# An eight-layer attention kernel: opening merged into the layers, its loads and constants reordered, routing and one table load moved

## The chip, the cores and the metric

The kernel runs on all 8 cores of one Trainium2 chip. The cores don't talk to one another. The metric is the device time in microseconds of the slowest core, as the median of several executions. A core has five engines, each with its own instruction stream: PE (TensorE), which multiplies matrices; DVE (VectorE), ACT (ScalarE) and POOL (GpSimd), which work element by element; and SP (SyncE), which here only issues DMAs.

## The reference

Two sequences of 1024 tokens with 128 features (`x`) go through eight layers. All sums over tokens run over the whole sequence, which is what ties the tokens together.

```python
xn = _layernorm(x)
s = xn
for i in range(8):
    Q = elu(s @ Wq[i] + bq[i]) + 1          # 16 heads x 64 = 1024 columns
    Kf = elu(s @ Wk[i] + bk[i]) + 1
    V = s @ Wv[i] + bv[i]
    KV, sumK = sum(Kf * V, axis=tokens), sum(Kf, axis=tokens)
    att = Q * KV / (Q * sumK + 1e-06)
    y = gelu(att @ Wo[i] + bo[i])
    s = _layer_norm(y + s, ...)
    h = gelu(gelu(s @ W1[i] + b1[i]) @ W2[i] + b2[i])    # 512 wide
    s = _layer_norm(h + s, ...)
g = silu(experts(xn))                        # 32 experts, 4 of them per token, and a shared one
return x + s * g
```

The weights of the experts per token come from a softmax of `xn @ gw + gb`, from which 4 of 8 groups and in them 4 of 32 experts are picked. The kernel calls this the routing.

## The kernel before

**Tiling.** Features lie on the 128 partitions, tokens along the columns. A core computes all 1024 tokens of one sequence in two halves of 512 columns, a and b, through seven layers; in the last layer, and for the experts, only the 256 tokens of which it writes the result. An item of a projection is one block of 128 output columns (0 to 7) for one half: three matmuls in an fp32r form, upper part times upper part and the two cross terms, so every weight and every state is first split into an upper and a lower part (`w_h`, `w_l`, `state_h`, `state_l`). Exponential, the maximum, the logarithm and the tanh that stands for the division follow on ACT and DVE.

**Order.** The order in which each engine does its items is written out by hand, one string per engine, for layers 0 to 6 (`PE_ORDER`, `ACT_ORDER`, `DVE_ORDER`, `POOL_ORDER`) and for the last layer (`PE_LAST` and so on). `bias_y`, `norm1_a`, `sum2_a` and the like in the text are such items; the letter behind it is the half. An item with a minus belongs to the layer before. PE's results go to eight PSUM banks; `wait_bank` makes an item wait until the item before it in its bank was read.

**The opening.** It is a block of its own (`nc.Block()`, lines 147 to 335), and the layers are a second one (from line 410). All engines go through the end of the first block before any begins the second. In the opening x is loaded in two halves (four blocks of 128 tokens each) by SP; ACT's queue loads `table_f` (the biases of the projections), the value weights, `table_g` and the first feed-forward weights. DVE takes mean and variance, ACT guesses 1/sqrt by a logarithm and an exponential (`guess_rstd`), DVE improves the guess and normalises (`xn`), PE transposes the eight blocks into `turn_ps0` and `turn_ps1`, ACT and DVE make `state_h`, `state_l` and `state` of them. POOL makes the constants (`ident`, `average`, `ones` and so on) and the lower parts of the key weights. PE then computes the logits of the routing, and DVE takes their maximum away.

**Routing.** DVE's 35 small steps of the routing (line 931, `def route`) are put between its items, two ahead of each, from a fixed item on. What sets the start and what is in them:

```python
                    routing_on = routing_on or kind == "scale_wo" and b == 1
                    if routing_on:
                        for _ in range(2):
                            next(next_of, None)
```

ACT takes the exponential of the logits (`prob`) ahead of the item lnc:0 of layer 0.

**Tables.** ACT holds one set of functions at a time: `EXP_LN` (exponential, logarithm) or `GELU` (gelu and tanh). `use(name)`, line 803, loads the other set where an item needs it; square and copy are in both, so they need none.

## Time and profile before

| | us |
|---|---|
| median of 3 runs | 600.31 (600.23 to 601.48) |
| the profiled execution | 600.22 |
| its span, first to last instruction of the slowest core | 598.5 |
| spans of the eight cores | 595.9 to 598.5 |
| busy: PE, ACT, DVE, POOL | 546.4, 519.2, 499.5, 78.1 |
| mean granted clock of TensorE on each core | 0.995 to 0.997 |

The profile is of one execution, and all times of instructions come from its slowest core, number 7. A time ahead of an instruction counts from the start of the span. The 1.7 us between the execution's own time and its span lie ahead of the first and behind the last instruction. Busy times overlap, so they don't add up.

### The profile page before, as it was taken

What the parts mean: (1) busy time and instruction counts of PE and PEld (TensorE: products, weight loads), DVE (VectorE), ACT (ScalarE), POOL (GpSimd) and SP (SyncE); (2) the same over time, 40 slices, a digit from 0 to 9 for tenths busy, and PEclk for the clock granted to TensorE, in tenths of its full rate; (3) what the DMA queues carried; (4) which work ended last, traced back from release to release, by engine and by line L of the source; (5) the groups of instructions that cost most, each with busy time, mean ns of one, the idle gap of its engine ahead of it and who ended that gap; (6) DMA issues with size and microseconds to landing.
All of it is one profiled execution on the core that took longest, in us unless ns stands there. A gap on an engine that the chain in (4) does not pass through costs nothing.

```text
span 598.5 us, 7367 instructions; the slowest of 8 cores (595.9 to 598.5 us)
## 1 busy us (share of the span) xinstructions
PE 546.4 (91%) x1922; PEld 351.7 (59%) x1922; DVE 499.5 (83%) x1297; ACT 519.2 (87%) x795; POOL 78.1 (13%) x148
## 2 busy tenths in 40 slices
PE   1799888999989999899998999989999899999993
PEld 0587344774547745477465774657645576456872
DVE  4799778996699958999589995899958999589952
ACT  3589889899998999979999899988999889997674
POOL 2400104001050010400103001030011300113000
PEclk9999999999999999999999999999999999999998
DMA  5370003101014010410004100051000500030000
GB/s 172 85 241 16 20 1 100 43 0 35 1 50 122 1 35 2 108 60 4 32 1 119 49 15 21 1 133 36 16 19 2 135 34 0 1 120 18 2 1 10
DMA packets 16378, 27.79 MB, mean 46 GB/s; under 512 B 2320, under 2 KB 5840, under 8 KB 16080
## 3 DMA queue, kind: packets, MB, share of 16 engines
q1 hardware_dynamic: 15616, 26.39, 15.0%
q10 hardware_dynamic: 720, 0.93, 0.5%
q8 instruction: 16, 0.26, 0.2%
q14 instruction: 26, 0.21, 0.1%
HBM read 27.14 MB, written 0.16 MB: 46 GB/s over the span
## 4 chain that ended last, share of the span: by engine, by line
DVE 41%; PE 32%; issue 13%; ACT 10%; DVEq 0%; ACTq 0%
PE bank L707 13%; DVE phi_k L1000 9%; DVE query L1021 7%; DVE phi_k L1009 6%; DVE query L1015 4%; ACT L805 3%; PE bank L681 2%; PE bank L756 2%; ACT query L845 2%; PE bank L685 2%; PE bank L682 2%; PE bank L767 2%; PE bank L750 2%; DVE state L1149 2%; PE bank L746 1%
## 5 line engine op out<-in xcount | busy, mean ns | idle before, releaser
L707 PE MATMUL bank<-query,wo_scaled 128*128 128x512 f32 (+1 forms) x240 | 107.6, 584 | 3.9 <-issue 1.9
L818 ACT ACTIVATE phi_k<-bank,bias_k_steps 128x512 int32<-128x512 f32 x128 | 87.4, 692 | 26.9 <-PE bank L685 26.5
L805 ACT ACT_TABLE_LOAD x76 | 97.5, 1283 | 1.3
L1000 DVE SCALAR_TENSOR_TENSOR phi_k<-bank,bias_k,phi_k 128x512 f32<-128x512 f32 x128 | 93.8, 745 | 2.7 <-ACT phi_k L818 2.7
L825 ACT ACTIVATE query<-bank,table_f 128x512 f32<-128x512 f32 (+1 forms) x120 | 79.1, 674 | 13.0 <-PE bank L685 12.4
L1021 DVE SCALAR_TENSOR_TENSOR query<-bank,bias_q,query 128x512 f32<-128x512 f32 (+1 forms) x120 | 85.6, 727 | 0.2
L1009 DVE CUSTOM_DVE_ANT_0 phi_k<-phi_k,bank 128x512 f32<-128x512 f32 x128 | 84.8, 682 | 0.0
L707 PEld LDWEIGHTS bank<-query,wo_scaled 128*128 128x128 f32 x240 | 44.1, 190 | 52.6 <-issue 38.0
L845 ACT ACTIVATE query<-query,half_ln_c 128x512 f32<-128x512 f32 (+1 forms) x120 | 74.3, 695 | 0.4 <-DVE half_ln_c L1036 0.3
L830 ACT ACTIVATE query<-query 128x512 f32<-128x512 f32 (+1 forms) x120 | 70.3, 615 | 1.9 <-DVE query L1021 1.8
L681 PE MATMUL bank<-state_h,wk_h 128*128 128x512 f32 x128 | 52.9, 413 | 11.2 <-DVE state_h L1168 6.1
L889 POOL TENSOR_TENSOR wv_l<-raw_v,wv_h 128x128 fp32r<-128x128 f32 x64 | 36.3, 600 | 164.7 <-DVE wv_h L1185 159.3
L1149 DVE SCALAR_TENSOR_TENSOR mid<-bank,table_g,y 128x512 f32<-128x512 f32 (+1 forms) x15 | 11.0, 733 | 50.9 <-ACT y L883 50.9
L756 PE MATMUL bank<-hidden,ff 128*128 128x512 f32 (+1 forms) x120 | 53.4, 578 | 0.0
L681 PE MATMUL bank<-state_h,wq_h 128*128 128x512 f32 (+1 forms) x120 | 47.8, 399 | 5.2 <-ACT y L878 5.2
L685 PE MATMUL bank<-state_l,wk_h 128*128 128x512 f32 x128 | 51.6, 403 | 0.9
L681 PE MATMUL bank<-state_h,wv_h 128*128 128x512 f32 x128 | 51.8, 404 | 0.6
L682 PE MATMUL bank<-state_h,wk_l 128*128 128x512 f32 x128 | 50.8, 397 | 0.0
L1015 DVE TENSOR_SCALAR query<-query 128x512 int32<-128x512 f32 (+1 forms) x120 | 49.6, 414 | 1.1 <-ACT query L825 1.1
L685 PE MATMUL bank<-state_l,wv_h 128*128 128x512 f32 x128 | 50.6, 395 | 0.0
L682 PE MATMUL bank<-state_h,wv_l 128*128 128x512 f32 x128 | 50.4, 394 | 0.0
L682 PE MATMUL bank<-state_h,wq_l 128*128 128x512 f32 (+1 forms) x120 | 47.2, 394 | 0.0
(176 smaller groups left out, 964.6 us busy)
## 6 DMA issues: line engine op xcount, KB each, us to landing
raw_k<-in_wqkv SPq DMA_DIRECT2D x16, 256.0 KB, 6.2
raw_q<-in_wqkv SPq DMA_DIRECT2D x16, 256.0 KB, 7.5
wo<-in_wo SPq DMA_DIRECT2D x16, 256.0 KB, 2.9
raw_v<-in_wqkv SPq DMA_DIRECT2D x14, 256.0 KB, 6.9
w<-in_w SPq DMA_DIRECT2D x1, 2176.0 KB, 14.3
ff<-in_ff SPq DMA_DIRECT2D x8, 256.0 KB, 6.7
spread<-weight_columns SPq DMA_DIRECT2D x10, 192.0 KB, 4.9
up<-in_ff SPq DMA_DIRECT2D x7, 256.0 KB, 3.1
```

The lines of the kernel that those rows point to most:

```text
L681: pe.matmul(o, w_h[m][g][:, cols], state_h[:, at], start=True, stop=False)
L682: pe.matmul(o, w_l[m][g][:, cols], state_h[:, at], start=False, stop=False)
L685: pe.matmul(o, w_h[m][g][:, cols], state_l[:, at], start=False, stop=True).then_inc(ready, 1)
L707: pe.matmul(bank_of(kind, 0, h)[:, 0:n], wg[:, b, :], query[u % RING_Q][:, 0:n], start=(b == 0), stop=(b == CB - 1)).then_inc(out_done[h], 1)
L805: sc.preload_act_table_set(name)
L818: sc.activation(phi_k[u % RING_K][:, :].bitcast(I32), bank_of("k", b, h)[:, :], ACT.Exp, scale=1.0 / K_STEPS, bias=bias_k_steps[:, layer, ...
L825: sc.activation(query[u % RING_Q][:, 0:n], bank_of("q", b, h)[:, 0:n], ACT.Exp, scale=1.0 / Q_STEPS, bias=table_f[:, layer, 0, b:b + 1]).t ...
L845: sc.activation(query[u % RING_Q][:, 0:n], query[u % RING_Q][:, 0:n], ACT.Tanh, scale=0.5, bias=half_c[:, b:b + 1]).then_inc(tanh_done, 1)
L1000: v.scalar_tensor_tensor(out=place, in0=bank_of("k", b, h)[:, :], scalar=bias_k1[:, layer, b:b + 1], in1=place.bitcast(I32), op0=ALU.add, ...
L1009: v.tensor_tensor_reduce(place[:, :], place[:, :], bank_of("v", b, h)[:, :], 1.0, 0.0, ALU.mult, ALU.add, part_kv[:, h, b:b + 1]).then_inc ...
L1015: v.tensor_scalar(place.bitcast(I32), place, 1.0, Q_STEPS, ALU.min, ALU.mult)\
L1021: v.scalar_tensor_tensor(out=place, in0=bank_of("q", b, h)[:, 0:n], scalar=bias_q1[:, layer, b:b + 1], in1=place.bitcast(I32), op0=ALU.add ...
```

## The change

It has five parts.

1. **One block.** The code of the opening stands ahead of the loops over items in the one block that is left. The two banks for the transposes are those that layers fill last for the first time (`TURN_A`, `TURN_B`: banks 6 and 3), and the items that fill them first wait for what is read from them. x and xn lie in the space of the experts' weights `w13`, whose load now waits until the transposes are done and x's own tokens are copied (by POOL, was DVE). x comes from the host laid out so that a partition's part of a half is one stretch of 2 KB, where it was four of 512 B.
2. **Loads.** ACT's queue loads `table_f` alone; SP loads x, keys, queries, values, `table_g`, `up` and the small ones, in that order.
3. **Opening steps in other places.** DVE: second query weights and the second `state_l` between its items of layer 0. ACT: both `state_h` ahead of the second key weights, four copies between its items of layer 0. The logits are computed by PE ahead of its item const of layer 0, and their five steps on DVE stand behind bias_y of layer 0.
4. **Multiplications of a constant.** PE multiplies `average` by `average` into bank 3, ten times ahead of the first transpose and four times between the two halves; nothing reads the result.
5. **Routing and a table.** The routing steps begin behind norm1_a; the exponential `prob` stands ahead of ln_var1_a. In the last layer `EXP_LN` is loaded ahead of square1 and square2 instead of behind them.

```diff
+            WARM = (10, 4)
...
-            @block.sync
-            def _(sp):
...
-                sc.dma_start(table_f[:, :, :, :], t["table_f"]).then_inc(tables_in, 16)
-                for g in range(2):
-                    load_projection(sc, 0, 2, g)
-                sc.dma_start(table_g[:, :, :], t["table_g"]).then_inc(tables_in, 16)
-                load_up(sc, 0)
...
+                for k in range(2):
+                    sp.dma_start(x[:, k * TB // 2:(k + 1) * TB // 2, :], x_tokens[:, k * TB // 2:(k + 1) * TB // 2, :])\
+                        .then_inc(x_in[k], 16)
+                for m in (1, 0, 2):
+                    for g in range(2):
+                        load_projection(sp, 0, m, g)
+                sp.dma_start(table_g[:, :, :], t["table_g"]).then_inc(table_g_in, 16)
+                load_up(sp, 0)
...
+                sp.wait_ge(turned, 2)
+                sp.wait_ge(x_own_kept, 1)
                 sp.dma_start(w13[:, :, :, :], t["w13"]).then_inc(w13_in, 16)
...
+                split_centres()
+                statistics(0)
+                bias_tables()
+                statistics(1)
+                normalise(0)
+                normalise(1)
+                state_lower_part(0)
+                split_query_weights(0)
+                late_opening = {3: (split_query_weights, 1), 6: (state_lower_part, 1)}
...
-                    routing_on = routing_on or kind == "scale_wo" and b == 1
+                    if logits_next:
+                        for _ in range(LOGIT_STEPS):
+                            next(next_of)
                     if routing_on:
                         for _ in range(2):
                             next(next_of, None)
+                    logits_next = (kind, layer) == ("bias_y", 0)
+                    routing_on = routing_on or (kind, h) == ("norm1", 0)
...
+                guess_rstd(0)
+                upper_key_weights(0)
+                guess_rstd(1)
+                state_upper_part(0)
+                state_upper_part(1)
+                upper_key_weights(1)
+                upper_value_weights(0)
...
+                late_opening = {2: (state_copy, 0), 3: (own_copy,), 4: (upper_value_weights, 1), 6: (state_copy, 1)}
...
+                    elif kind in ("square1", "square2") and layer == LAST:
+                        use(EXP_LN)
...
+                def keep_busy(times):
+
+                    for _ in range(times):
+                        pe.matmul(idle_ps[:, 0:P], average[:, :], average[:, :], start=True, stop=True)
+
+                pe.wait_ge(consts, CONSTANTS)
+                keep_busy(WARM[0])
+                for k in range(2):
+                    for block_ in range(TB // 2):
+                        pe.wait_ge(opened, mark[f"normed{k * TB // 2 + block_}"])
+                        ins = pe.transpose(turn_ps[k][:, block_ * P:(block_ + 1) * P], xn[:, k * TB // 2 + block_, :], ident[:, :])
+                    ins.then_inc(turned, 1)
+                    if k == 0:
+                        keep_busy(WARM[1])
```

**ACT, the opening.** Before, from behind the second root to the first exponential of layer 0 (`wk_h1` is the upper part of the second key weights, `phi_k0` the first item of keys; the branches are the ends and the beginning of blocks):

```order
L271 ACTIVATE wk_h1<-raw_k1 128x512
L272 ACTIVATE raw_k1<-raw_k1 128x512
L280 ACTIVATE state_h<-turn_ps0 128x512
L276 ACTIVATE wv_h0<-raw_v0 128x512
L280 ACTIVATE state_h<-turn_ps1 128x512
L284 ACTIVATE state<-turn_ps0 128x512
L293 ACTIVATE x_own_t<-turn_ps0 128x256
L276 ACTIVATE wv_h1<-raw_v1 128x512
L284 ACTIVATE state<-turn_ps1 128x512
L129 UNCONDITIONAL_BRANCH
L799 UNCONDITIONAL_BRANCH
L818 ACTIVATE phi_k0<-bank7,bias_k_steps 128x512
```

And now, from the second root (the first two rows) on; bank 6 and bank 3 are the old `turn_ps0` and `turn_ps1`:

```order
L906 ACTIVATE ln_var_x<-var 128x4
L908 ACTIVATE rstd<-ln_var_x 128x4
L921 ACTIVATE state_h<-bank6 128x512
L921 ACTIVATE state_h<-bank3 128x512
L912 ACTIVATE wk_h1<-raw_k1 128x512
L913 ACTIVATE raw_k1<-raw_k1 128x512
L917 ACTIVATE wv_h0<-raw_v0 128x512
L957 ACTIVATE phi_k0<-bank7,bias_k_steps 128x512
L964 ACTIVATE query0<-bank5,table_f 128x512
L925 ACTIVATE state<-bank6 128x512
L964 ACTIVATE query1<-bank0,table_f 128x512
L928 ACTIVATE x_own_t<-bank6 128x256
```

Both `state_h` now stand ahead of the second key weights, and `phi_k0` comes after one value copy instead of behind five other instructions and the blocks' ends; four of these stand between the queries.

**DVE, the end of layer 0's attention.** Before, behind the second `wo_scaled` (line 931 and, in the changed kernel, line 514 are the routing's steps; names in them are its buffers):

```order
L1061 TENSOR_TENSOR wo_scaled<-wo1,half_mean_v 128x512
L931 TENSOR_TENSOR prob<-prob,tot 128x64
L931 TENSOR_TENSOR hi2<-prob 128x32
L1021 SCALAR_TENSOR_TENSOR query13<-bank0,bias_q1,query13 128x512
L931 TENSOR_TENSOR lo2<-prob 128x32
L931 TENSOR_TENSOR first<-hi2 128x16
L1021 SCALAR_TENSOR_TENSOR query14<-bank3,bias_q1,query14 128x512
L931 TENSOR_TENSOR second<-hi2 128x16
L931 TENSOR_TENSOR lo2<-lo2 128x16
L1021 SCALAR_TENSOR_TENSOR query15<-bank4,bias_q1,query15 128x512
L931 TENSOR_TENSOR second<-second,lo2 128x16
L931 TENSOR_TENSOR score<-first,second 128x16
```

And now the same place:

```order
L736 TENSOR_TENSOR wo_scaled<-wo1,half_mean_v 128x512
L696 SCALAR_TENSOR_TENSOR query13<-bank0,bias_q1,query13 128x512
L696 SCALAR_TENSOR_TENSOR query14<-bank3,bias_q1,query14 128x512
L696 SCALAR_TENSOR_TENSOR query15<-bank4,bias_q1,query15 128x512
L870 TENSOR_SCALAR wq_h0<-raw_q0 128x512
L870 TENSOR_SCALAR wk_h0<-raw_k0 128x512
L749 TENSOR_SCALAR bias_y<-bank3,table_g 128x1
L514 TENSOR_TENSOR logits<-bank3,gb 128x64
L514 TENSOR_REDUCE most<-logits 128x2
L514 TENSOR_TENSOR logits<-logits,most 128x64
L514 TENSOR_SCALAR half_b1<-b13 128x17
L514 TENSOR_SCALAR half_sb2<-sb2 128x1
```

No routing step is left between the queries; the five steps of the logits stand behind `bias_y`.

**DVE, the feed-forward stage of layer 0.** Before, from norm1_b (`mid`) on to the last split of weights:

```order
L1149 SCALAR_TENSOR_TENSOR mid<-bank4,table_g,y 128x512
L1157 TENSOR_SCALAR y_h<-mid,table_g 128x512
L1161 SCALAR_TENSOR_TENSOR y_l<-mid,table_g,y_h 128x512
L1115 SCALAR_TENSOR_TENSOR y<-mid,table_g,y 128x512
L1197 SCALAR_TENSOR_TENSOR wq_l1<-raw_q1,wq_h1 128x512
L1191 TENSOR_SCALAR wk_h1<-raw_k1 128x512
L1185 CAST wv_h0<-raw_v0 128x512
L1197 SCALAR_TENSOR_TENSOR wk_l0<-raw_k0,wk_h0 128x512
L1185 CAST wv_h1<-raw_v1 128x512
L1180 CAST up_h<-up 128x512
L1197 SCALAR_TENSOR_TENSOR wk_l1<-raw_k1,wk_h1 128x512
```

And now, from norm1_b on:

```order
L828 SCALAR_TENSOR_TENSOR mid<-bank4,table_g,y 128x512
L514 TENSOR_TENSOR masked<-masked,drop 128x64
L514 MAX best<-masked 128x8
L836 TENSOR_SCALAR y_h<-mid,table_g 128x512
L514 MAX best<-masked 128x8
L514 TENSOR_TENSOR more<-masked,best 128x64
L840 SCALAR_TENSOR_TENSOR y_l<-mid,table_g,y_h 128x512
L514 TENSOR_TENSOR tie0<-masked,best 128x2x32
L514 TENSOR_TENSOR cw<-masked,best 128x64
L794 SCALAR_TENSOR_TENSOR y<-mid,table_g,y 128x512
L514 TENSOR_REDUCE col<-more 128x2
L514 TENSOR_SCALAR col<-col 128x2
```

Between the same four items there are now four pairs of routing steps, and nine more steps follow, two ahead of each of the weight splits, until `cw<-cw,prob`. In the last layer (the diff shows it) ACT's ACT_TABLE_LOAD stands ahead of the square, at both norms.

## Rows read from the trace of the kernel before

**Rows 1.** The page: span, chain by engine, groups (busy us, mean ns, idle before)
```profile
span 598.5 us, 7367 instructions; the slowest of 8 cores (595.9 to 598.5 us)
...
DVE 41%; PE 32%; issue 13%; ACT 10%; DVEq 0%; ACTq 0%
...
L805 ACT ACT_TABLE_LOAD x76 | 97.5, 1283 | 1.3
...
L889 POOL TENSOR_TENSOR wv_l<-raw_v,wv_h 128x128 fp32r<-128x128 f32 x64 | 36.3, 600 | 164.7 <-DVE wv_h L1185 159.3
```

**Rows 2.** Timeline, opening: start, us, engine, line, op, count, [idle before <-releaser]
```profile
8.54 0.87 DVE L190 BATCH_NORM_STATS2 parts<-x 128x6 f32<-128x128 f32 x4 [2.99 <-DMA x<-in_x]
...
9.86 0.17 DVE L196 TENSOR_SCALAR var<-moments 128x4 f32<-128x4 f32 x1
...
10.96 0.63 ACT L271 ACTIVATE wk_h<-raw_k 128x512 fp32r<-128x512 f32 x1 [4.93 <-DMA raw_k<-in_wqkv]
...
13.53 1.69 DVE L208 TENSOR_SCALAR xn<-x,moments,rstd 128x128 f32<-128x128 f32 x4
...
20.94 0.77 PE L681 MATMUL bank<-state_h,wk_h 128*128 128x512 f32 x1 [1.77 <-PEq L129]
...
22.59 0.69 ACT L818 ACTIVATE phi_k<-bank,bias_k_steps 128x512 int32<-128x512 f32 x1 [2.84 <-PE bank L685]
...
23.32 0.75 DVE L1000 SCALAR_TENSOR_TENSOR phi_k<-bank,bias_k,phi_k 128x512 f32<-128x512 f32 x1 [2.70 <-ACT phi_k L818]
```

**Rows 3.** Windows: stretch, us, busy PE PEld DVE ACT POOL, PEclk, DMA, GB/s
```profile
2.00:13.00 11.00, 1.16 (x4) 0.73 (x4) 4.83 (x27) 3.70 (x9) 1.11 (x5) 1.00 0.77 227
23.32:28.84 5.52, 5.52 (x18) 4.37 (x17) 4.37 (x8) 3.47 (x6) 3.47 (x8) 1.00 0.54 120
30.00:42.00 12.00, 12.00 (x53) 9.65 (x52) 12.00 (x33) 10.04 (x19) 0.00 (x0) 1.00 0.94 293
```

**Rows 4.** Timeline of TensorE's matmuls, first projections of layer 0
```profile
26.62 0.53 PE L682 MATMUL bank<-state_h,wq_l 128*128 128x512 f32 x1
...
28.38 0.40 PE L685 MATMUL bank<-state_l,wq_h 128*128 128x512 f32 x1
```

**Rows 5.** Groups of the opening block (0 to 20.9 us)
```profile
L215 DVE SCALAR_TENSOR_TENSOR wq_l<-raw_q,wq_h 128x512 fp32r<-128x512 f32 x2 | 1.4, 692 | 0.1
...
L213 DVE TENSOR_SCALAR wq_h<-raw_q 128x512 fp32r<-128x512 f32 x2 | 0.8, 418 | 0.0
```

**Rows 6.** Windows: first of eleven tanh to gelu_y_a, layers 0, 1
```profile
54.87:69.82 14.95, 12.91 (x35) 5.83 (x33) 14.54 (x50) 13.09 (x19) 2.50 (x3) 1.00 0.11 36
131.58:144.40 12.82, 12.28 (x36) 5.93 (x35) 11.71 (x34) 12.76 (x19) 2.53 (x3) 1.00 0.12 41
```

**Rows 7.** Windows, routing steps alone (line 931): us, VectorE busy (count), clock, DMA
```profile
76.70:83.70 7.00, 3.22 (x15) 1.00 0.00 0
```

**Rows 8.** Timeline of VectorE, layer 0: attention's end and feed-forward stage
```profile
63.35 1.23 DVE L931 TENSOR_TENSOR hi<-prob 128x32 f32<-128x32 f32 x1
...
86.06 0.75 DVE L1149 SCALAR_TENSOR_TENSOR mid<-bank,table_g,y 128x512 f32<-128x512 f32 x1 [2.29 <-ACT y L883]
...
88.53 0.75 DVE L1115 SCALAR_TENSOR_TENSOR y<-mid,table_g,y 128x512 f32<-128x512 f32 x1 [0.41 <-ACT y L868]
...
95.04 0.75 DVE L1149 SCALAR_TENSOR_TENSOR state<-bank,table_g,y 128x512 f32<-128x512 f32 x1 [1.83 <-ACT y L883]
```

**Rows 9.** Timeline of the last layer's two norms, all engines
```profile
580.73 0.38 ACT L873 ACTIVATE y<-bank 128x256 f32<-128x256 f32 x1 [1.37 <-PE bank L726]
...
581.39 0.59 PE L738 MATMUL bank<-y,average 128*128 128x256 f32 x2
...
582.43 0.47 ACT L878 ACTIVATE y<-bank,ln_eps 128x256 f32<-128x256 f32 x1
...
590.43 0.67 PE L738 MATMUL bank<-y,average 128*128 128x256 f32 x2 [0.56 <-ACT y L873]
591.60 0.47 ACT L878 ACTIVATE y<-bank,ln_eps 128x256 f32<-128x256 f32 x1
```

839 lines of the change are left out of this document (421 added, 418 removed).

## The prediction

> **What bounds the kernel now.** The page comes first: its chain of waits puts 41% of the span on VectorE, 32% on TensorE and 10% on ScalarE, over a span of 598.5 us [rows 1]; the rest of the 600.22 us of this execution (1.7 us) lies around the span. So three engines hand work to one another, and an edit is worth what it shortens in the stage where it stands. There are four such places: the opening, the end of layer 0's attention, layer 0's feed-forward stage, and the last layer.
>
> In the timeline of the opening [rows 2] the reader is to see four things. VectorE waited 2.99 us for the second half of x, until 8.54. ScalarE waited 4.93 us for the first key weights, until 10.96. The second half was normalised only after that, because ScalarE takes its root behind the key weights. And the first projection starts at 20.94, after the whole opening block is done, so that VectorE's first item of layer 0 runs at 23.32.
>
> **Opening, the loads.** Now 256 KB each of values v0 and v1 travel beside x and the keys on ScalarE's queue. The opening moved 227 GB/s, and SyncE's queue alone, later, 293 [rows 3]. After the change only x (0.52 MB) and the bias table (0.10 MB) lie ahead of the keys. From 2 us on, at 260 GB/s (between the two rows), x's second half is in at 4.4; I add 0.6 for the landing and take 5.0, and 6.0 for k0. Bounds: 4.5 at the higher rate with little to add, and 8.5, what it was.
>
> The Trainium skill (DMA: Bandwidth & Descriptors, "Issuing engines are not separate DMA queues") says that transfers issued by different engines run on the same 16 DMA engines and interleave. By it one queue loses nothing, and v no longer takes turns with x. The 293 GB/s of one queue agree.
>
> **Opening, the chain.** The second half's statistics start at 5.6 (behind four small bias instructions) and take 1.5 (from 8.54 to behind the variance at 9.86 + 0.17) [rows 2], so its variance is there at 7.1. VectorE then normalises both halves. Four xn took 1.69 beside GpSimd's key split [rows 2]; with three small steps ahead I take 2.5 for the first half and 1.7 for the second, hence 11.4 (bounds 10.6 and 12.6). The second root still stands behind k0's two passes, 6.0 + 1.3 = 7.3, in time.
>
> PE's added multiplications: four stand between the two halves' transposes. No row shows a 128-column fp32 one. From below: four transposes of 128 columns, 1.16 us, 0.29 each [rows 3]. From above: 0.44 each, the spacing of 512 columns at the slow level, thirteen matmuls from 20.94 to 26.62 [rows 2, 4]. I take 0.43, at the upper bound, as the array will be at that level: 1.7 us from about 10.0 to 11.7, then four transposes until 12.9. Without them the transposes would end near 11.8, so this edit costs up to 1.1. The ten ahead cost nothing: even begun at 4 us they end at 8.3, before there is an xn.
>
> ScalarE then makes state_h (0.6), k1's two passes (1.2) and v0's upper part (0.6), each like the key copy of 0.63 [rows 2]. The first exponential starts at 15.2 where it was 22.59, VectorE's first item at 15.95 where it was 23.32: **-7.4**.
>
> Not all is kept. What was done ahead of layer 0 now stands in its first items: split_query_weights(1), 0.42 + 0.69 [rows 5], and one state_l of the same shape, 0.69, are 1.8 us of VectorE. In its first 5.52 us VectorE worked 4.37 and idled 1.15 [rows 3], waiting on the slow projections; that idle time covers as much. GpSimd's splits now run beside these items; 0.3 for that. So -7.4 + 0.65 + 0.3 = **-6.4**. ScalarE's extra copies (two of 0.6, one of 0.4, one of 0.6) fit in front of VectorE, which is behind by then. After that VectorE had no gap until layer 0's attention ends, so the shift passes on.
>
> The clock: the first projections ran at 0.44 us per matmul, 1.2 GHz, until 26.62, after 5.7 us of unbroken work, then at 0.25 (seven of them from 26.62 to 28.38), 2.4 GHz [rows 2, 4]. The granted clock of the profile's stretches reads 1.00 throughout [rows 3], so the spacing is the evidence. The multiplications may bring the rise forward, but ScalarE's first exponential waits for its own queue at 15.2, not for PE, which can start at 12.9. I count nothing.
>
> **Routing, moved later.** Before, two of its steps stood ahead of each VectorE item from scale_wo:1 on; after, from the item behind norm1_a on. Layer 1's attention has no routing. From the first of its eleven tanh to gelu_y_a layer 1 took 12.82, layer 0 14.95 [rows 6]. Difference, the gain: **-2.1**. The one long step (1.23 us, [rows 8]) is in it. The five logit steps behind bias_y (0.2 each) fall where VectorE waits for gelu_y_a; if that cover is gone they cost 0.3. The exponential of the logits now stands on ScalarE ahead of ln_var1_a: +0.15.
>
> In the feed-forward stage the first 16 steps find as many as before (15 in 3.22 us, 0.21 each) [rows 7]. Then 19 are new. Two fall into norm1_b's wait (2.29 us) and cost nothing; 6 stand ahead of mid_hi_b, mid_lo_b and sum2_a, and 11 among the weight splits, 17 x 0.2 = 3.4 us. VectorE idled 0.41 before sum2_a and 1.83 before norm2_a [rows 8]: 3.4 - 0.41 - 1.83 = 1.2 late at norm2_a, and behind it, without a gap, state_hi, state_lo, sum2_b and layer 1's first phi_k. **+1.2**.
>
> A step's length is itself in doubt. One of them, hi, took 1.23 us, where the others of the stage took 0.21 [rows 7, 8]; it reads two SBUF operands, and GpSimd adds up wo_scaled from about that time, once VectorE has scaled it. Five of the new steps will run beside GpSimd's value split. A blocked step would wait for what is left of GpSimd's instruction, at most 0.60 [rows 1], by my estimate 0.45: bounds 0 and 5 x 0.45 = 2.2. I take 0.4, nearer to the lower end, as only one step in sixteen was lengthened so. The Trainium skill (SBUF — State Buffer, "Who interferes with whom") says that a VectorE instruction with two SBUF inputs contends with a GpSimd instruction that reads SBUF, and the second fully blocks. By it the 2.2 is the likelier end.
>
> Sum of the move: -2.1 + 0.15 + 1.2 + 0.4 = **-0.35**.
>
> **Last layer, the table.** ScalarE idled 1.37 before square1_a at 580.73; after it came a load of 1283 ns [rows 1], then ln at 582.43 [rows 9]. Put ahead, the load fits in the 1.37. The ln then waits for PE's average, two matmuls from 581.39 lasting 0.59, so 582.00 with 0.02 on top: -0.43. The second norm: PE's average from 590.43 lasting 0.67, ln at 591.12 instead of 591.60: -0.48. Sum **-0.9**. If it didn't fit (table needing more than 1.37), each excess would come off.
>
> The Trainium skill (ScalarE: Activation LUTs, "What ACT_TABLE_LOAD costs") gives 1283 ns plus a drain of about 1380 ns per switch. By that, an estimate: 2.66 us don't fit in 1.37, each square is 1.3 late, and the last layer would lose about 0.9 x 2 instead of gaining. The row speaks against it: from the square's start to ln's start there are 1.70 us, 0.38 for the square, 1.30 for the switch.
>
> **Sum.** 600.22 - 6.4 - 0.35 - 0.9 = 592.6. This execution lies 0.1 below the median of the three runs (600.31), so the same holds for it: **592.5**.
>
> **The rivals.**
> - *PE is fast early* (12%). The multiplications lift the array to 2.4 GHz: the four cost 0.9 instead of 1.7, four transposes 0.6 instead of 1.16, so the chain is 1.4 shorter: 591.1. For it: the rise came after steady work. Against: gaps of several us between the ten and the four.
> - *x lands no earlier* (13%). If 8 cores' common demand sets the landing, x's second half comes at 8.5, its variance at 10.0 instead of 7.1: +2.9, 595.4. For it: 0.52 MB took until 8.54. Against: the opening moved 227 GB/s, 2.5 MB in its 11 us [rows 3], most of it not x.
> - *Routing blocks in the feed-forward stage* (8%): the five steps beside GpSimd's split cost 2.2 instead of 0.4, +1.8, 594.3. For it: hi's 1.23. Against: one of sixteen [rows 8].
> - *The table switch outlasts its cover* (3%): were a switch twice its 1.28 us, 1.2 to 1.3 of it would stand ahead of each square, so each norm would lose 0.9 instead of gaining 0.45: +2.7, 595.2. Against: the 1.30 between square and ln [rows 9].
> - *Slower* (5%). One queue doesn't carry the opening. The first exponential stands behind v0, 1.92 MB into the queue. To lose 7.6 and 1.2 more it must start at 24.0, v0 must land at 23.4: a rate under 90 GB/s from 2 us on. 601.5 or more. Against: 293 from that queue.
> - *Nothing comes out* (2%): PE at the slow level and GpSimd's later splits stall VectorE's early items by what was won, 600.
>
> **How the numbers follow.** The forecast has 57%, by itself 590.8 to 594.3 (normalising 10.6 to 12.6, contention 0 to 0.7). A change within 0.2% (1.2 us) can't be told from none here. The rivals up to 595.4 are in the range; with the fastest landing added to the first rival, 589.5 to 596. Faster by over 0.2%: 57 + 12 + 13 + 8 + 3 = 93; within: 2; slower: 5.
>
> **What would show it.** Of the changed kernel: the second BATCH_NORM wait ends near 5; four average matmuls between the transposes, some 1.7 us, and PE's first projection near 13; the first phi_k exponential near 15.2; eleven tanh to gelu_y in 12.8; norm2_a of layer 0 without a wait before it, where there were 1.83 us; table load directly behind gelu_y in the last layer, ln 0.02 behind PE's average. Wrong it would be if a wait for a DMA stood before the first exponential, or if VectorE waited in layer 0's first 10 us for more than 1 us in all.

## The result, and the profile after

The changed kernel took 592.89 us as the median of four runs (592.64 to 594.09), the kernel before 600.31 in its first three runs. The ratio is 0.9874, with a 95% interval of 0.9852 to 0.9896: faster by 1.0 to 1.5 per cent. Forecast were 592.5 and a range of 589.5 to 596. In some executions the cores of one die or of both ran at a lower granted clock and took longer, whatever the kernel; no ratio here uses them, and where a profile shows it (the repeat `again`, cores 2 to 5, 0.943 to 0.945), these cores are left out.

The page of the changed kernel (slowest core: number 2), the lines that answer to [rows 1]:

```profile
span 591.1 us, 7431 instructions; the slowest of 8 cores (588.5 to 591.1 us)
...
DVE 46%; PE 29%; issue 15%; ACT 9%; DMA 1%; DVEq 0%; ACTq 0%
...
L897 ACT ACT_TABLE_LOAD x76 | 97.5, 1283 | 1.4
```

The span fell by 7.4 us, as the time did. The shares of the chain don't tell where: VectorE's rose by 5% of the span, some 30 us, which is far more than the gain, so the chain runs through other engines in places where nothing changed. The marks below tell it. The timeline of the opening, the lines that answer to [rows 2]:

```profile
2.58 3.83 PE L1115 MATMUL bank<-average 128*128 128x128 f32 x20 [2.58 <-POOL tie L1050]
...
7.29 0.86 DVE L534 BATCH_NORM_STATS2 parts<-w 128x6 f32<-128x128 f32 x4
7.36 0.61 ACT L912 ACTIVATE wk_h<-raw_k 128x512 fp32r<-128x512 f32 x1
...
11.45 1.91 PE L1115 MATMUL bank<-average 128*128 128x128 f32 x8
11.62 1.11 DVE L552 TENSOR_SCALAR w<-w,moments,rstd 128x128 f32<-128x128 f32 x4
...
13.15 1.06 PE L1122 MATMUL bank<-ident,w 128*128 128x128 f32 x4
...
13.87 0.78 PE L1104 MATMUL bank<-state_h,wk_h 128*128 128x512 f32 x1
14.25 0.60 ACT L921 ACTIVATE state_h<-bank 128x512 fp32r<-128x512 f32 x1 [1.96 <-PE bank L1122]
...
15.69 0.39 PE L1105 MATMUL bank<-state_h,wq_l 128*128 128x512 f32 x1
...
16.30 0.68 ACT L957 ACTIVATE phi_k<-bank,bias_k_steps 128x512 int32<-128x512 f32 x1
...
17.11 0.75 DVE L675 SCALAR_TENSOR_TENSOR phi_k<-bank,bias_k,phi_k 128x512 f32<-128x512 f32 x1 [2.71 <-ACT phi_k L957]
...
19.09 0.72 DVE L557 TENSOR_SCALAR wq_h<-raw_q 128x512 fp32r<-128x512 f32 x1
```

On this core no wait for a DMA stands ahead of the second half's statistics or the key weights any more. (`w` is x, which now lies in the space of `w13`; each fp32 multiplication counts as two records, so x20 are the ten and x8 the four.) ScalarE waits 1.96 us for the second half's transposes, which began only when the four multiplications were through. The matmuls are at 0.39 us from 15.69 on, so the clock's rise came 1.8 us behind the first projection (5.7 before, [rows 2, 4]); as means over the cores it is 1.5 and 5.1.

On other cores such waits are left, shorter ones: VectorE waited for x's second half on three of them (0.3 to 0.9 us; on all eight before, 1.8 to 3.1), ScalarE for the first keys on five (0.6 to 1.5; before 2.8 to 4.9). Core 4 has:

```profile
6.78 0.87 DVE L534 BATCH_NORM_STATS2 parts<-w 128x6 f32<-128x128 f32 x4 [0.77 <-DMA w<-in_x]
...
7.58 0.63 ACT L912 ACTIVATE wk_h<-raw_k 128x512 fp32r<-128x512 f32 x1 [1.49 <-DMA raw_k<-in_wqkv]
```

The clock's rise at 15.69 was the second on core 2. The ten multiplications took 3.83 us there and 4.62 on core 1, so the array sped up while they ran; but in the 4.0 us that TensorE then waited for the first normalised block the granted clock fell again. Core 2 behind that (stretch, us, busy PE, PEld, DVE, ACT, POOL, granted clock, DMA share, GB/s):

```profile
8.80:15.60 6.80, 5.19 (x20) 4.68 (x21) 5.35 (x18) 2.36 (x6) 1.47 (x4) 0.50 0.80 254
```

On core 1 alone of the eight the fall came late enough, at 10.4, for the first of the four to run fast:

```profile
9.76 1.27 PE L1115 MATMUL bank<-average 128*128 128x128 f32 x8
```

One core alone misleads here. In the kernel before, core 7 was late in the opening, in the changed one core 2 was. So the table takes the same marks from the timelines of all eight cores and gives their means, in us (the first phi_k is VectorE's first item of layer 0, the first tanh the end of its projections on ScalarE):

| stretch | before | after | change | forecast |
|---|---|---|---|---|
| start to VectorE's first phi_k | 22.85 | 16.07 | -6.78 | -7.4 |
| to the first tanh of layer 0 | 31.32 | 32.76 | +1.44 | +0.95 |
| to gelu_y_a | 15.00 | 12.82 | -2.18 | -2.1 |
| to norm1_a | 6.29 | 6.84 | +0.55 | +0.15 |
| to norm2_b of layer 0 | 28.43 | 29.61 | +1.18 | +1.6 |
| to norm1_a of layer 6 | 417.38 | 417.60 | +0.22 | 0 |
| to norm1_a of the last layer | 61.40 | 60.99 | -0.41 | -0.43 |
| to its norm2_a | 9.16 | 8.70 | -0.46 | -0.48 |
| to the issue of the store | 2.21 | 2.23 | +0.02 | 0 |
| sum: issue of the store | 594.05 | 587.62 | -6.43 | -7.7 |

The start differs from one execution to the next without any edit: the three kernels with the old opening untouched (before, b_table, b_route) have their first exponential at 22.09 to 22.57, three with the new one (after, table_all, route_waits) at 15.08 to 15.36. From the first tanh on, stretches that no edit touches repeat to 0.15 us, most of them to 0.03. So a difference in the first marks of less than 0.3 to 0.5 us says nothing by itself.

On the slowest core the store was issued at 594.79 before (core 7) and at 588.78 after (core 2), 6.0 us earlier, and from there to the end of the span it took 3.7 us before and 2.3 after. These 1.4 us of the two profiled executions are in no part of the forecast, and without them the time would have been near 594.3.

VectorE behind the attention of layer 0, and one piece of the feed-forward stage (answers to [rows 8]):

```profile
62.25 0.22 DVE L749 TENSOR_SCALAR bias_y<-bank,table_g 128x1 f32<-128x1 f32 x1 [1.30 <-PE bank L1161]
62.38 0.21 DVE L514 TENSOR_TENSOR logits<-bank,gb 128x64 f32<-128x64 f32 x1
...
62.72 0.67 ACT L1000 ACTIVATE y<-bank,bias_y 128x512 f32<-128x512 f32 x1
...
64.10 0.74 DVE L789 SCALAR_TENSOR_TENSOR y<-state,zero,y 128x512 f32<-128x512 f32 x1
...
85.39 0.51 DVE L514 TENSOR_TENSOR logits<-tie,col 128x64 f32<-128x64 f32 x1
...
86.70 0.47 DVE L514 TENSOR_TENSOR cw<-cw,logits 128x64 f32<-128x64 f32 x1
87.21 0.38 DVE L514 TENSOR_TENSOR cw<-cw,more 128x64 f32<-128x64 f32 x1
...
89.19 0.74 DVE L828 SCALAR_TENSOR_TENSOR state<-bank,table_g,y 128x512 f32<-128x512 f32 x1
89.96 0.73 DVE L847 TENSOR_SCALAR state_h<-state,table_g 128x512 fp32r<-128x512 f32 x1
```

The wait of 1.30 us stands ahead of `bias_y`; the logit steps come behind it and push sum1_a (`y<-state`, line 789), which starts 0.7 us behind ScalarE's gelu (62.72 + 0.67). From 85.36 on GpSimd splits value weights, and three steps with two inputs take 0.38 to 0.51 instead of 0.22. Ahead of norm2_a (line 828, 89.19) there is no wait left, where there were 1.83 us. Behind it GpSimd is at work for another 4.15 us, where it was 2.45, and `state_h` takes 0.73 where it took 0.49. The last layer's first norm (answers to [rows 9]):

```profile
574.22 1.28 ACT L897 ACT_TABLE_LOAD   x1
...
575.57 0.39 ACT L1014 ACTIVATE y<-bank 128x256 f32<-128x256 f32 x1
...
576.23 0.59 PE L1188 MATMUL bank<-y,average 128*128 128x256 f32 x2
...
576.87 0.48 ACT L1022 ACTIVATE y<-bank,ln_eps 128x256 f32<-128x256 f32 x1 [0.91 <-PE bank L1188]
```

The load fills the wait ahead of the square, and the logarithm starts 0.05 behind TensorE's average: 1.30 behind the square's start instead of 1.70.

### The profile page after: what moved, and what is told of

Its sections match the earlier page's. It is cut to its first block, busy times and chain, and to the rows that moved or that the text cites. A ratio compares the mean times of both kernels' runs of the same rounds, so it can differ in the third digit from the quotient of the medians.

```text
span 591.1 us, 7431 instructions; the slowest of 8 cores (588.5 to 591.1 us)
## 1 busy us (share of the span) xinstructions
PE 549.5 (93%) x1950; PEld 354.9 (60%) x1950; DVE 499.7 (85%) x1296; ACT 518.8 (88%) x795; POOL 80.2 (14%) x149
## 4 chain that ended last, share of the span: by engine, by line
DVE 46%; PE 29%; issue 15%; ACT 9%; DMA 1%; DVEq 0%; ACTq 0%
PE bank L1147 14%; DVE phi_k L675 11%; DVE query L696 8%; DVE phi_k L684 7%; DVE query L690 4%; ACT L897 2%; PE bank L1218 2%; DVE state L828 2%; PE bank L1176 1%; PE bank L1206 1%; ACT query L982 1%; PE bank L1200 1%; PE bank L1196 1%; PE bank L1188 1%; PE bank L1197 1%
## 5 line engine op out<-in xcount | busy, mean ns | idle before, releaser
L964 ACT ACTIVATE query<-bank,table_f 128x512 f32<-128x512 f32 (+1 forms) x120 | 79.3, 674 | 11.2 <-PE bank L1110 10.4
L1085 POOL TENSOR_TENSOR wo_scaled_sum<-wo_scaled 128x512 f32<-128x512 f32 x7 | 9.0, 1281 | 284.3 <-DVE wo_scaled L736 284.3
```

The source lines that it names most:

```text
L964: sc.activation(query[u % RING_Q][:, 0:n], bank_of("q", b, h)[:, 0:n], ACT.Exp, scale=1.0 / Q_STEPS, bias=table_f[:, layer, 0, b:b + 1]).t ...
```

## The experiments

All marks are means over the eight cores' timelines, in us. "Theory 1" and "theory 2" are those of the expectation just above, written before the run. The ratios of w_none, w_ten, loads_act, route_waits, act_order, best1 and best2 have intervals that overlap with that of the changed kernel, so their times don't tell these kernels apart; the marks do. w_ten, loads_act and b_pad rest on two runs each.

| kernel | first exponential | first phi_k | first tanh | norm2_b, layer 0 | store issued | ratio to before (interval) |
|---|---|---|---|---|---|---|
| before | 22.13 | 22.85 | 54.17 | 103.90 | 594.05 | 1 |
| after | 15.27 | 16.07 | 48.83 | 98.10 | 587.62 | 0.9874 (0.9852 to 0.9896) |
| w_none | 14.54 | 15.34 | 47.77 | 97.86 | 587.24 | 0.9876 (0.9863 to 0.9888) |
| w_ten | 14.64 | 15.44 | 47.77 | 97.06 | 586.55 | 0.9854 (0.9837 to 0.9872) |
| loads_act | 15.78 | 16.58 | 49.26 | 98.54 | 588.10 | 0.9890 (0.9873 to 0.9907) |
| b_table | 22.09 | 22.81 | 54.13 | 103.83 | 593.28 | 0.9985 (0.9976 to 0.9993) |
| b_route | 22.56 | 23.29 | 54.45 | 103.33 | 593.55 | 0.9980 (0.9971 to 0.9989) |
| table_all | 15.08 | 15.89 | 48.67 | 98.79 | 596.91 | 1.0028 (1.0017 to 1.0038) |
| route_waits | 15.36 | 16.16 | 48.94 | 97.28 | 586.84 | 0.9865 (0.9850 to 0.9879) |
| act_order | 14.14 | 14.96 | 47.28 | 96.77 | 586.26 | 0.9858 (0.9840 to 0.9877) |
| best1 | 13.90 | 15.18 | 46.95 | 95.70 | 585.19 | 0.9843 (0.9828 to 0.9858) |
| best2 | 13.95 | 14.76 | 47.70 | 96.66 | 586.15 | 0.9838 (0.9823 to 0.9854) |
| b_pad | 22.39 | 23.11 | 54.27 | 104.10 | 594.23 | 599.2 and 599.8 us |

**The changed kernel again** (no edit).

> The changed kernel once more, unaltered, as the base of this group. Both theories: 592 to 594 us, a ratio to the kernel before of 0.987; mean over the eight cores of the start of layer 0's first phi_k on VectorE near 16.1 us (22.85 before).

One run took 592.91 us. On cores 0, 1, 6 and 7 the store was issued at 586.4 to 588.9, as in the first profile, where all eight lay between 586.3 and 588.8; their first phi_k stood at 14.8 to 17.3. Both theories expected that.

**Multiplications of the constant.**

```diff
-            WARM = (10, 4)
+            WARM = (0, 0)
```

> No multiplications of the constant, neither the ten nor the four. Theory 1 (they are only in the way: the four hold up the second half's transposes): transposes and state_h of the second half 1.2 us earlier, first phi_k about 1.1 us earlier than in the unaltered one, all of it kept, time lower by about 1. Theory 2 (they bring TensorE's clock up, which rose at 15.3 us in the changed kernel and at 26.6 before): first phi_k about 1 us earlier as well, but the matmuls stay at 0.43 us each until some 5 us behind the first projection, VectorE waits in its first items for 1 us or more, and by the first tanh of layer 0 the gain is gone: time the same or up to 1 us higher.

and `WARM = (10, 0)`:

> The ten multiplications ahead of the first transpose stay, the four between the halves are left out. Theory 1 (the four only hold up): as without any, first phi_k 1.1 us earlier and the time lower by about 1. Theory 2 (all are needed to bring the clock up): rise some 2 us or more later than 15.3, VectorE waits in layer 0's first items, time within 0.5 of the unaltered one.

Without the four (w_ten against the changed kernel) the first phi_k came 0.63 us earlier, a little over half of what theory 1 says, and the store 1.07. The missing 0.43 came between phi_k and the first tanh, where VectorE's splits and conversions met less of GpSimd's work: `wq_h` took 0.42 us in the mean and not 0.68. The ten made no difference to phi_k (15.34 and 15.44). The clock rose later, at 16.0 and 16.1 us instead of 14.3, and yet VectorE had no wait over 0.15 us between its first phi_k and the first tanh. So theory 1 holds for the four: they are in the way. The opening of w_ten's slowest core shows it, with the second transposes at 11.77 and ScalarE's wait halved:

```profile
11.37 1.11 DVE L552 TENSOR_SCALAR w<-w,moments,rstd 128x128 f32<-128x128 f32 x4
11.43 0.60 ACT L921 ACTIVATE state_h<-bank 128x512 fp32r<-128x512 f32 x1 [2.09 <-PE bank L1122]
11.77 1.24 PE L1122 MATMUL bank<-ident,w 128*128 128x128 f32 x4 [0.37 <-DVE w L552]
13.04 0.60 ACT L921 ACTIVATE state_h<-bank 128x512 fp32r<-128x512 f32 x1 [1.02 <-PE bank L1122]
```

w_none kept less (0.38 at the store) for another reason: on four of its cores the clock fell in layer 0's feed-forward stage. Windows and the `down` matmuls of core 2 of w_none, and then of core 0, shifted by the 1.4 us between the two:

```profile
72.00:76.00 4.00, 2.60 (x10) 1.25 (x8) 3.86 (x14) 3.46 (x5) 0.00 (x0) 1.00 0.00 0
76.00:78.00 2.00, 2.00 (x4) 0.93 (x5) 0.33 (x3) 1.90 (x4) 0.00 (x0) 0.58 0.00 0
...
76.32 5.29 PE L1206 MATMUL bank<-hidden,ff 128*128 128x512 f32 x8
```

```profile
70.60:74.60 4.00, 2.60 (x10) 1.28 (x8) 3.85 (x14) 3.46 (x5) 0.00 (x0) 1.00 0.00 0
74.60:76.60 2.00, 2.00 (x5) 1.01 (x6) 0.35 (x2) 1.92 (x4) 0.00 (x0) 1.00 0.00 0
...
74.89 3.60 PE L1206 MATMUL bank<-hidden,ff 128*128 128x512 f32 x8
```

TensorE had done the same in both (2.60 us of work in 4), and on one core the granted clock went to the level of 1.2 GHz and on the other it stayed at 2.4. The eight `down` matmuls (`hidden,ff`) took 5.29 us instead of 3.60, and norm2_a came 1.5 to 1.6 us later on the four cores. What decides between the two was not found.

**Value loads on ScalarE's queue.**

```diff
-                for m in (1, 0, 2):
+                for m in (1, 0):
                     for g in range(2):
                         load_projection(sp, 0, m, g)
-                sp.dma_start(table_g[:, :, :], t["table_g"]).then_inc(table_g_in, 16)
-                load_up(sp, 0)
...
                 sc.dma_start(table_f[:, :, :, :], t["table_f"]).then_inc(table_f_in, 16)
+                for g in range(2):
+                    load_projection(sc, 0, 2, g)
+                sc.dma_start(table_g[:, :, :], t["table_g"]).then_inc(table_g_in, 16)
+                load_up(sc, 0)
```

> The two value loads, table_g and the up weights are issued by ScalarE's queue again, beside x and the keys on SyncE's. Theory 1 (the place in the order of loads matters, since all share the same engines): x's second half and the key weights land 1.5 to 3 us later than in the unaltered one, the first phi_k 1 to 3 us later, time higher by 1 to 2.5. Theory 2 (the layout of x in 2 KB pieces and the one block made the difference, not the queue): first half of x and keys land within 0.5 us of the unaltered one, time the same.

The second half's statistics started at 7.30 instead of 6.49, the first key copy at 9.12 instead of 6.99, but the first exponential only 0.51 later and the store 0.48, hardly more than the start differs between executions. That is less than theory 1 has, and the landings moved more than theory 2 has. The slowest core's rows have the waits back:

```profile
8.70 0.87 DVE L532 BATCH_NORM_STATS2 parts<-w 128x6 f32<-128x128 f32 x4 [1.96 <-DMA w<-in_x]
9.72 0.63 ACT L914 ACTIVATE wk_h<-raw_k 128x512 fp32r<-128x512 f32 x1 [2.90 <-DMA raw_k<-in_wqkv]
```

x and the keys are issued as in the changed kernel, and they land later when values travel beside them. The Trainium skill (DMA: Bandwidth & Descriptors, "Issuing engines are not separate DMA queues") says that transfers issued by different engines run on the same 16 DMA engines and interleave, and these rows agree. But of the opening's 6.8 us the order of loads is worth about 0.5. The marks show where the rest lies: the second half's transposes ended at 15.24 before and at 13.17 after (2.07 earlier), and from there to the first exponential it took 6.89 us before and 2.10 after (4.79 less). In these 4.79 lie the end of the first block, the splits, copies and logits that stood ahead of it, and ScalarE's new order. No run has one block without the moved steps, or x in its old layout in the new opening, so how the gain divides among them is not shown.

**The last layer's table alone**, on the kernel before:

```diff
+                    elif kind in ("square1", "square2") and layer == LAST:
+                        use(EXP_LN)
```

> The kernel before with one part of the change alone: in the last layer the table for the logarithm is loaded ahead of the two squares. Theory 1 (the load of 1.28 us fits in the 1.37 us that ScalarE waits for the square's input): each norm of the last layer 0.43 us shorter, 0.9 together, time 0.9 below the kernel before, which is within what the total can tell, so the two norms in the trace decide. Theory 2 (a table switch takes longer than the load's own row shows): the squares start up to 1.3 us later, the norms get 0.9 us longer each.

The first norm became 0.40 us shorter. The second became 0.46 shorter on five cores and 0.07 to 0.12 on three, where TensorE's two average matmuls took 1.01 to 1.07 instead of 0.67. On these three (0, 5 and 7) the granted clock had fallen to 0.50 before or while they ran, at 588.9 to 590.3. Rows of core 5, and a window of it:

```profile
590.11 1.01 PE L738 MATMUL bank<-y,average 128*128 128x256 f32 x2 [0.56 <-ACT y L875]
591.16 0.48 ACT L880 ACTIVATE y<-bank,ln_eps 128x256 f32<-128x256 f32 x1 [1.20 <-PE bank L738]
...
590.40:592.00 1.60, 0.72 (x2) 0.01 (x1) 0.00 (x0) 0.81 (x2) 0.00 (x0) 0.50 0.00 0
```

Theory 1 holds; with the load out of the way, TensorE's clock decides what is left of the gain.

**The routing alone**, on the kernel before:

```diff
-                        if layer == 0 and b == 0:
-                            sc.activation(prob[:, :, :], lg[:, :, :], ACT.Exp).then_inc(prob_ready, 1)
...
+                        if (kind, layer, h) == ("ln_var1", 0, 0):
+                            sc.activation(prob[:, :, :], lg[:, :, :], ACT.Exp).then_inc(prob_ready, 1)
...
-                    routing_on = routing_on or kind == "scale_wo" and b == 1
                     if routing_on:
                         for _ in range(2):
                             next(next_of, None)
+                    routing_on = routing_on or (kind, h) == ("norm1", 0)
```

> The kernel before with one part of the change alone: the routing steps begin behind norm1_a instead of at scale_wo:1, and the exponential of the logits stands ahead of ln_var1_a; the logits themselves stay in the opening. Theory 1 (VectorE is the bound at the end of layer 0's attention, and has some waits in the feed-forward stage): gelu_y_a 2.1 us earlier, norm1_a 1.95 earlier, norm2_b of layer 0 0.7 us earlier, as 1.2 are given back; time 0.35 to 0.8 below the kernel before. Theory 2 (the steps cost as much wherever they stand): 2.1 earlier at gelu_y_a and nothing left at norm2_b; time the same.

First tanh to gelu_y_a 12.82 (-2.18), to norm1_a +0.14 for the exponential, to norm2_b of layer 0 +1.19: together -0.85. Theory 1, with its sizes. The changed kernel has 0.41 more between gelu_y_a and norm1_a; what differs there are the logits, VectorE's five steps and TensorE's four small matmuls for them, which hold the next ones up by 0.37 us.

**The table ahead of square1_a in all layers.**

```diff
-                    elif kind in ("square1", "square2") and layer == LAST:
+                    elif kind == "square1" and h == 0 or kind == "square2" and layer == LAST:
```

> The changed kernel, and the table is loaded ahead of square1_a in layers 0 to 6 too. Theory 1 (loading ahead pays only where the square waits longer than the load takes; there it waits 0.1 to 0.3 us): the square starts 1.0 to 1.2 us later, the logarithm then waits for TensorE's average, 0.60 + 1.1 us behind the square's start, instead of 0.60 + 1.28: norm1_a of each layer 0.8 to 1.0 us later, time 592.9 + 7 x 0.9 = about 599. Theory 2 (a load can be hidden behind TensorE's average wherever it stands): the same time or less.

The kernel took 602.5 us, nine to ten more. gelu_y_a to norm1_a of layer 0 got 0.85 longer, as theory 1 has it; in layers 1 to 6 it was 1.3 to 1.4 each (8.36 from norm2_b of layer 0 to norm1_a of layer 6), more than forecast. Why, the rows of layer 1 on core 7 show, first of the changed kernel, then of table_all:

```profile
141.04 0.58 ACT L1014 ACTIVATE y<-bank 128x512 f32<-128x512 f32 x1
141.63 1.28 ACT L897 ACT_TABLE_LOAD   x1
142.93 0.69 ACT L1022 ACTIVATE y<-bank,ln_eps 128x512 f32<-128x512 f32 x1
```

```profile
140.50 1.28 ACT L897 ACT_TABLE_LOAD   x1
141.80 0.60 ACT L1014 ACTIVATE y<-bank 128x512 f32<-128x512 f32 x1
143.67 0.69 ACT L1022 ACTIVATE y<-bank,ln_eps 128x512 f32<-128x512 f32 x1 [1.28 <-PE bank L1188]
```

There the square did not wait at all (in layer 0 it had waited 0.28). The load behind it lay under TensorE's average and cost nothing; ahead of it all of its 1.28 us is lost, 3.17 from its start to the logarithm against 1.89. Theory 1, with the price of each layer given by its own wait.

**The routing in VectorE's waits.**

```diff
+                BETWEEN = ("mid_hi", "mid_lo", "sum1", "y1_hi", "y1_lo", "upper_q", "sq1_hi", "sq1_lo")
+                IN_WAITS = {("norm1", 0, 0): LOGIT_STEPS + 6, ("norm1", 0, 1): 8, ("norm2", 0, 0): 5}
...
-                    if logits_next:
-                        for _ in range(LOGIT_STEPS):
-                            next(next_of)
-                    if routing_on:
-                        for _ in range(2):
-                            next(next_of, None)
...
+                    between = layer == 0 and routing_on and kind in BETWEEN
+                    for _ in range(2 if between else IN_WAITS.get((kind, layer, h), 0)):
+                        next(next_of)
+                    if kind == "norm1":
+                        routing_on = h == 0
```

> The changed kernel with the routing's 40 steps put into VectorE's own waits of layer 0: five logit steps and six more ahead of norm1_a, two ahead of each of the eight items up to norm1_b, eight ahead of norm1_b, five ahead of norm2_a. Theory 1 (the change's remaining cost of the routing is the steps outside the waits: 0.38 us of logit steps ahead of sum1_a, 1.2 us in the feed-forward stage): norm1_a 0.4 us earlier, norm2_b of layer 0 1.2 to 1.6 us earlier, time 591.3 to 591.8. Theory 2 (VectorE is not what decides there, ScalarE's chain is): at most 0.4 us earlier at norm2_b, time as the changed kernel's.

sum1_a now follows the gelu at once, behind a wait of 0.36 us, and norm1_a came 0.32 us nearer to gelu_y_a, norm2_b of layer 0 0.82 earlier at 97.28, 0.91 against its own first phi_k: between the theories, nearer to the first. Eight steps ahead of norm1_b were too many, that stretch grew by 0.44.

**ScalarE's order.**

```diff
                 state_upper_part(0)
-                state_upper_part(1)
                 upper_key_weights(1)
                 upper_value_weights(0)
+                state_upper_part(1)
```

> The changed kernel with one edit: on ScalarE the second key weights and the first value weights stand ahead of the second state_h. Theory 1: ScalarE waited 2.0 us for the second half's transposes; 1.9 us of copies fit into it, the first exponential then starts behind state_h, near 14.0 instead of 15.3 as the mean over the cores, time lower by about 1.3. Theory 2 (TensorE's first item of keys, or VectorE's splits, are ready only at 15.2): no more than 0.3 us.

First exponential 1.13 us earlier, first tanh 1.55, store 1.36, although one core lost 1.4 to a fall of the clock as in w_none. Theory 1: ScalarE's wait for the second transposes, 1.82 us in the mean, went down to 0.31.

**The parts put together.** best1 has the edits of route_waits (with 6 ahead of norm1_b and 2 ahead of sum2_a), of act_order, `WARM = (10, 0)`, and

```diff
                 split_query_weights(0)
-                late_opening = {3: (split_query_weights, 1), 6: (state_lower_part, 1)}
+                split_query_weights(1)
+                late_opening = {6: (state_lower_part, 1)}
```

> The changed kernel with four edits: ten multiplications but not the four; on ScalarE the second key weights and the first value weights ahead of the second state_h; on VectorE the second query weights split ahead of the first phi_k instead of behind it; the routing steps in VectorE's waits (11 ahead of norm1_a, two each up to norm1_b, 6 ahead of norm1_b, 2 of sum2_a, 5 of norm2_a). Theory 1 (the first exponential waits for ScalarE's own queue, so filling its wait for the transposes brings it forward): first exponential near 13.8 us (14.6 without the four alone), norm2_b of layer 0 near 95.3, time 589.5 to 590.5. Theory 2 (TensorE, with the clock not yet up, or VectorE's splits set the first phi_k): first phi_k no earlier than 15.4, time 590.8 to 591.3, which is the two known gains alone.

best2 is the same without this last diff.

> As the one before, but the second query weights are split behind the first phi_k as in the changed kernel. Theory 1: first phi_k 0.3 to 0.5 us earlier than there, as VectorE is free sooner, and the 1.1 us come back behind it, so that the first tanh of layer 0 is 0.3 to 0.7 us later. Theory 2 (ScalarE's queue sets the first phi_k in both): first phi_k at the same time, first tanh 1.1 us later.

best1 took 590.92 us as a median, best2 590.29; their intervals overlap, so they can't be told apart, and both just overlap that of the changed kernel. The exponential moved as theory 1 of best1 says (13.90), but the time is in the range of theory 2. Without the four the clock rose at 16.3 to 16.6, the first items were short of TensorE, and VectorE waited 0.7 to 0.8 us. act_order, which has the four and the same order up to there, had its first tanh 0.42 us earlier than best2 (47.28 and 47.70) although its first phi_k came 0.2 later than there. So once the first exponential is early enough, the clock's rise does count, as theory 2 has it. Splitting ahead moved phi_k 0.42 later and the first tanh 0.75 earlier (theory 1 of best2's expectation). Falls of the clock took 1.3 to 1.7 us on two cores of best1 and three of best2.

**Ten multiplications in the kernel before.**

```diff
                 pe.wait_ge(consts, 10)
+                for _ in range(10):
+                    pe.matmul(turn_ps[1][:, 0:P], average[:, :], average[:, :], start=True, stop=True)
```

> The kernel before with one edit: ten multiplications of the constant average ahead of its first transpose, while TensorE waits for x anyway. It is to tell two things apart. First, the clock: if the multiplications bring it up for good, the first projections run at 0.23 us per matmul and the first tanh of layer 0 is 1 us earlier; if a stretch of rest takes it down again, the rise stays 5 us behind the first projection and nothing moves. Second, the last store: on the cores on which a packet of instructions was fetched within 1 us of its issue it took 3.0 to 3.75 us, on all others 2.2 to 2.5. Theory 1 (the fetch is TensorE's own code, and where it falls depends on how many instructions stand ahead): with more instructions ahead the fetch moves away from the store, the store takes 2.2 to 2.5 us on all eight cores, and the time is 0.8 to 1.4 us lower. Theory 2 (the store's length is chance, or depends on the blocks): 3 us and more on several cores, time as before.

The clock rose as late as before (25.3, before 25.5), and no mark moved by more than the start does between executions. On four cores the granted clock had been up at 5.4 to 6.7, behind the ten, and was down again by 8.8 to 10.1, ahead of the first transpose. TensorE had nothing to do in between, so the second case of the expectation holds. The store took 2.25 to 2.28 us on all eight cores, from its issue to the end of the span. First the store on core 7 of the kernel before (window of 595.7 to 596.4; queue: packets, MB, share; then the issue with KB and us to its landing, from the window of its issue), then on b_pad's slowest core:

```profile
q1 hardware_dynamic: 251, 0.12, 60.5%
q8 instruction: 1, 0.02, 8.0%
...
out<-x_own SPq DMA_DIRECT2D x1, 128.0 KB, 3.3
```

```profile
q1 hardware_dynamic: 272, 0.13, 10.3%
...
out<-x_own SPq DMA_DIRECT2D x1, 128.0 KB, 1.9
```

The two runs took 599.2 and 599.8 us where the kernel before has 599.9 to 600.8 in most, and 599.8 to 601.0 in the five of the same group: lower by 0.4 to 1, less than the 1.4 of the store alone, and two runs are few.

## Why the prediction was right in its number, and where its steps were not

The number came out within 0.4 us, and that is luck: the chain up to the store gained 6.4 in the mean, and 6.0 on the slowest core, instead of 7.7, and the store gained 1.4 that nobody had counted.

- **The opening, -7.4: right in its mechanism and near in its size.** The first exponential was forecast at 15.2 and came at 15.27 in the mean. The gain is -6.78 because the starting point was that of a late core (22.59, mean 22.13). Inside, the landings were put too early: x's second half at 5.0, and where VectorE waited for it, it was there at 6.3 to 6.9 (8.61 in the mean before); the keys at 6.0, and where ScalarE waited, at 6.4 to 7.6. So there was a wait for a DMA ahead of the first exponential, which the prediction names as a sign of being wrong. It cost little, since each piece behind it had been put a little long: 0.9 late at the second half's statistics (6.49 in the mean for 5.6) was 0.5 late behind the normalisation (11.9 for 11.4), 0.3 behind the transposes (13.2 for 12.9) and 0.1 at the first exponential. The rival that x lands no earlier, at 8.5, is out.
- **The four multiplications, up to 1.1: they took 1.9 us (forecast 1.7) and cost 0.63 at phi_k and 1.07 at the store.** The rival that they run at 2.4 GHz came true on one core of the eight. On seven they took 1.91 to 1.92 us; on core 1 they took 1.27, and its phi_k was the first of all (14.85). As the slowest core sets the time, that changed nothing. The clock did rise earlier behind the four, and "I count nothing" held in this kernel, but only because ScalarE's own queue was late; in best1 and best2 it did not hold. The ten "cost nothing", but they have a use that the forecast didn't see: with them the packet of instructions beside the last store is gone (see b_pad).
- **The steps moved behind the opening, +0.95: mis-sized, +1.44.** Work of 1.8 us against 0.9 us of waits in the mean (I had 1.15 from core 7) leaves 0.9, and 0.5 is contention with GpSimd, for which 0.3 was taken: `wq_h` took 0.68 us in the mean instead of 0.42 (the row at 19.09 above), a query's conversion 0.50 instead of 0.45.
- **The logit steps, 0: the step that failed.** They were said to fall where VectorE waits for gelu_y_a. The long wait stands ahead of `bias_y`, so it is over when they come; of the wait behind it route_waits shows 0.36 us, and the steps take 1.12. They cost 0.32 by route_waits, and 0.41 against b_route, where TensorE has no logits there either; the 0.3 named for the case without cover was near.
- **The end of attention, -2.1 and +0.15: right,** -2.18 and +0.14, as b_route shows by itself.
- **The feed-forward stage, +1.6: too much, +1.18, and made up otherwise.** At norm2_a, where all of it was to be, only 0.68 had come: norm1_b was 0.27 nearer to norm1_a than before, and the stretch behind it 0.94 longer. The other 0.50 came between norm2_a and layer 1's first phi_k, for which the forecast had nothing: GpSimd's splits now ended later and ran beside `state_h` (0.73 instead of 0.49) and the two steps of sum2_a's parts (0.58 and 0.84 instead of 0.43 and 0.69). The steps beside GpSimd did lengthen, by 0.30, 0.25 and 0.16 us. The Trainium skill (SBUF — State Buffer, "Who interferes with whom") has such pairs contend; the trace agrees in kind, and the rival with 2.2 us of it is out.
- **The last layer, -0.9: right,** -0.87, and -0.72 alone. The Trainium skill (ScalarE: Activation LUTs, "What ACT_TABLE_LOAD costs") adds a drain to a switch; here the square starts 0.07 us behind the end of the load. The rival by which the switch outlasts its cover is out.
- **Not in the sum: +0.22 between layer 0 and layer 6,** 0.03 to 0.04 in each layer, which every kernel with one block has (417.58 or more, those with two 417.43 or less) and whose cause stays open, **and -1.4 from the last store.**

## What to carry to other kernels

Cover counts only where the work really stands in the wait: a step behind the instruction that waits gets none of that wait, and a table load helps in a wait of its own length and costs nearly all of it in a shorter one. When the slowest core is another one in each profile, take each mark over all cores before you size a term. Work that keeps an engine's clock up is worth something only if that engine is waited for next, and it must not stand ahead of work that is.

## What the runs showed of the hardware

- **A fetch of instructions beside the last store.** Queue q8, which the profile calls "instruction", moves 16 packets of 16 KB in a run. In the kernels before, b_table, b_route and w_none, such a packet fell 0.4 to 1.3 us behind the store's issue on 16 of 32 cores, and there the store took 3.08 to 3.79 us to the end of the span; on the other 16, and on all 8 cores of every kernel without a packet there, 2.2 to 2.5. These four kernels have 1922 records of multiplications on TensorE, all others 1942 or 1950. Ten more matmuls at the start, and nothing else, moved the last packet from 590.4 to 597.2 (before) to 584.1 to 586.2 (b_pad), ahead of the store. That the packets are TensorE's code is inferred from this; it wasn't seen directly.
- **Falls of the clock by chance.** After the same work, TensorE's granted clock fell on some cores and not on others. In layer 0's feed-forward stage it fell on 4 of 8 in w_none, 1 in act_order, 2 in best1, 3 in best2 and none in the rest, at 1.3 to 1.7 us each. In layer 0's first items, at 19.2 to 20.9 us, it fell on 3 cores of the changed kernel, 4 of table_all and 3 of route_waits, and cost nothing there, as VectorE was not waiting for TensorE (32.77 us from phi_k to the first tanh on these cores of the changed kernel, 32.61 to 32.81 on the others). The rise differs likewise: in the kernel before it came 3.6 to 6.1 us behind the first projection. The Trainium skill (TensorE: Matmul & The Clock Gate, Part 1) says that one kernel runs a different number of matmuls ahead of the rise from run to run; these rows agree.
